# Attention denominators as 16 rows, spread by a matrix product, and a later place for ScalarE's exponential and gelu

**Profile.** One profiled execution on the slowest core, in us unless ns is written; L12 is line 12 of the kernel. 1 busy time (PEld: TensorE's weight loads), 2 busy tenths in 40 slices (PEclk: granted clock), 3 DMA queues, 4 the chain that ended last, 5 costly groups with the idle time before them and its releaser, 6 DMA issues.

```text
span 1152.9 us, 15879 instructions
## 1 busy us (share of the span) xinstructions
PE 924.3 (80%) x4698; PEld 582.4 (51%) x4725; DVE 784.5 (68%) x2683; ACT 310.9 (27%) x631; POOL 411.7 (36%) x481
## 2 busy tenths in 40 slices
PE   3899999946617988997997979979979799694606
PEld 1556565612202645655664656556647566473404
DVE  3543343132182667698997997989979989989891
ACT  1121211100000544125143152251342523525020
POOL 3022121036355235535445265355463622312000
PEclk9999999968859998898798798987988888877656
DMA  7521111287537004332333243333223400000000
GB/s 241 153 88 59 53 67 45 76 317 223 187 112 240 31 4 133 129 100 83 109 95 104 86 146 117 106 89 109 92 82 112 147 27 10 1 10 1 10 0 9
DMA packets 29962, 109.66 MB, mean 95 GB/s; under 512 B 4003, under 2 KB 7447, under 8 KB 28479
## 3 DMA queue, kind: packets, MB, share of 16 engines
q0 software_dynamic: 14400, 70.79, 19.5%
q1 hardware_dynamic: 14539, 37.18, 9.7%
q10 hardware_dynamic: 948, 0.79, 0.3%
HBM read 94.65 MB, written 14.08 MB: 94 GB/s over the span
## 4 chain that ended last, share of the span: by engine, by line
PE 59%; issue 12%; DVE 10%; ACT 7%; DMA 6%; POOL 4%; POOLq 1%; SPq 0%; DVEq 0%; ACTq 0%
PE ps L1244 10%; PE ps L1339 10%; PE ps L1113 10%; PE ps L1196 6%; DMA arena<-planes,islot 5%; PE ps L1279 4%; PE ps L1224 4%; PE ps L1138 3%; ACT arena L584 3%; PE ps L1347 3%; POOL arena L375 2%; PE ps L1288 2%; DVE arena L914 1%; DVE side L913 1%; DMA arena<-in_x 1%
## 5 line engine op out<-in xcount | busy, mean ns | idle before, releaser
L375 POOL DMA_INDIRECT arena<-planes,islot x180 | 209.8, 1166 | 84.4 <-issue 50.4
L1244 PE MATMUL ps<-wbig,xnT 128*125 128x512 f32 x320 | 148.1, 606 | 4.7 <-ACT xnT L537 4.7
L1196 PE MATMUL ps<-arena 128*128 128x512 bf16 x513 | 137.8, 407 | 3.2 <-issue 1.7
L1279 PE MATMUL ps<-knT,side 128*125 128x256 f32 x320 | 91.0, 435 | 55.6 <-ACT side L558 55.6
L1339 PE MATMUL ps<-arena 128*128 128x16 f16 (+1 forms) x1260 | 118.5, 243 | 20.8 <-issue 12.8
L1339 PEld LDWEIGHTS ps<-arena 128*128 128x128 f16 x1260 | 118.2, 232 | 25.9 <-issue 17.7
L1279 PEld LDWEIGHTS ps<-knT,side 128*125 128x125 f32 x320 | 67.6, 217 | 74.7 <-ACT side L558 58.0
L1244 PEld LDWEIGHTS ps<-wbig,xnT 128*125 128x125 f32 x320 | 59.6, 192 | 74.4 <-issue 66.8
L411 POOL TENSOR_TENSOR side<-side 128x500 f32<-128x500 f32 x40 | 42.3, 1058 | 137.3 <-ACT side L558 136.7
L332 POOL TENSOR_TENSOR rs<-rs,minus_half 125x2 f32<-125x2 f32 (+1 forms) x60 | 42.8, 714 | 132.1 <-DVE rs L702 110.2
L832 DVE TENSOR_TENSOR arena<-iotaN,ecol 128x768 f16 x30 | 27.4, 959 | 76.0 <-PE ps L1196 60.2
(11 more groups left out here) (215 smaller groups left out, 1611.1 us busy)
## 6 DMA issues: line engine op xcount, KB each, us to landing
wbig<-in_w_first SPq DMA_DIRECT2D x5, 1024.0 KB, 14.9
wbig<-in_w_ffn SPq DMA_DIRECT2D x5, 1024.0 KB, 13.7
planes<-arena SPq DMA_DIRECT2D x10, 375.0 KB
arena<-planes,islot POOLq DMA_INDIRECT x180, 4.7
R_kept<-arena SPq DMA_DIRECT2D x10, 250.0 KB
x_kept<-arena SPq DMA_DIRECT2D x10, 250.0 KB
q_kept<-arena SPq DMA_DIRECT2D x10, 250.0 KB
arena<-q_kept SPq DMA_DIRECT2D x10, 250.0 KB, 5.1
```

Of the source, the lines that this page charges most:

```text
L375: nc.gpsimd.indirect_dma_start(rows[:, u, :], None, planes[:, :], bass.IndirectOffsetOnAxis(ap=islot[:, s, u:u + 1], axis=0)).then_inc(row ...
L1196: last = nc.tensor.matmul(ps[:, 7, :], d_ap, rows[:, u, D * j:D * j + D], start=False, stop=False, skip_group_check=True)
L1244: nc.tensor.matmul(ps[0:T, j % 2, :], yT[:, k, :], WqT[:, j, k, :], start=(k == 0), stop=False)
L1279: last = nc.tensor.matmul(ps[0:T, 3 + h, NK * f:NK * f + NK], vT[:, f, h, :], knT[:, f, :], start=True, stop=True)
```

**Timings so far.**

| | before |
|---|---|
| median of 3 runs | 1159.55 us (1157.61 to 1162.73) |
| profiled execution, its own time | 1154.73 us |
| profiled execution, span | 1152.9 us |
| TensorE busy | 924.3 us (80%) |
| VectorE busy | 784.5 us (68%) |
| ScalarE busy | 310.9 us (27%) |
| GpSimd busy | 411.7 us (36%) |
| chain that ended last | TensorE 59%, issue 12%, VectorE 10%, ScalarE 7%, DMA 6%, GpSimd 4% |

**Reference program.**

```python
# _L0_mix_ref: linear attention, H = 16 heads of D = 32, EPS = 1e-15
q = relu(qkv[:, :, 0]).reshape(B, N, H, D)
k = relu(qkv[:, :, 1]).reshape(B, N, H, D)
v_pad = concatenate([v, ones_like(v[..., :1])], axis=-1)
vk = einsum('bnhc,bnhd->bhcd', v_pad, k)
vk_q = einsum('bnhd,bhcd->bnhc', q, vk)
proj_input = (vk_q[..., :-1] / (vk_q[..., -1:] + EPS)).reshape(B, N, C)
return proj_input @ proj_weight.T + proj_bias

# _L0_ffn_ref: 8 heads, 2 x 256 keys, top 16 of each and top 16 of the pairs
s0 = einsum('bshq,eq->bshe', l2norm(q0), l2norm(keys0))   # s1 likewise
sc0, ix0 = top_k(s0, K)                                   # sc1, ix1 likewise
cs = (sc0[..., :, None] + sc1[..., None, :]).reshape(b, s, H, K * K)
fs, pos = top_k(cs, K)
w = softmax(fs, axis=-1)
inner = einsum('bsd,bshkd->bshk', hidden_states, expert_down[fi])
act = gelu(inner)
out = einsum('bshk,bshko->bso', act * w, expert_up[fi])
```

**Patch.** The sums of the keys now stand in `Kc`, 128x4x16, whose 16 columns are the heads. The four denominator products of a tile accumulate in one 16x125 block, ScalarE copies that, and VectorE inverts it. A matrix of ones and zeros `Eh` (16x4x128), made once by transposing `Kc` before the key sums are multiplied in, lets four more products per tile (`spread`) repeat the inverted values over the channels in PSUM; VectorE multiplies the queries by them (`attend`) after the first head that it sorts in an iteration (h = 1) and no longer at the iteration's end. On TensorE `project` moves from ahead of the queries to behind the first scores, and ScalarE's `projection_out` likewise. ScalarE's exponential and gelu move behind the fourth scores' copy, the exponential first. In the prologue `spread` and `attend` follow each tile's denominators, and `sum_up(0)` moves ahead.

```diff
@@ -89,7 +89,7 @@
         qm = arena[:, 19560:20060].rearrange("p (g t) -> p g t", g=4)
         gnn = arena[0:T, 20072:20584]
         dp = arena[:, 20584:21096]
-        den, projS = dp[:, 0:4 * T].rearrange("p (g t) -> p g t", g=4), dp[0:T, :]
+        den, projS = dp[0:16, 0:T], dp[0:T, :]
         fs = arena[0:T, 21096:21224].rearrange("p (h r) -> p h r", h=H)
         posi = arena[0:T, 21224:21352].bitcast(U32).rearrange("p (h r) -> p h r", h=H)
         fi = arena[0:T, 21352:21480]
@@ -97,7 +97,7 @@
         rows = arena[:, 21736:26344].bitcast(BF16).rearrange("p (u c) -> p u c", u=GC)
         D1 = arena[:, 26344:27496].bitcast(BF16).rearrange("p (s u n) -> p s u n", s=RING, u=GC)
         icol = arena[:, 27496:27496 + NC + GROUPS_MAX * GC].bitcast(U32)
-        Kb = arena[:, 27832:28344].rearrange("p (g c) -> p g c", g=4)
+        Eh = arena[0:16, 27832:28344].rearrange("p (g c) -> p g c", g=4)
         bq3 = arena[0:65, 28344:29368].bitcast(BF16)
 
         wmem = side[:, 2548:3752]
@@ -146,6 +146,7 @@
         hT1 = sb("hT", [128, KC, T])
         hT = [hT1, side[:, 2048:2548].rearrange("p (k t) -> p k t", k=KC)]
         ksum = sb("ksum", [128, 4])
+        Kc = arena[:, 18320:18384].rearrange("p (g h) -> p g h", g=4)
         pin = xnT[:, 1, :, :]
         res = sb("res", [T, D])
         bmean = sb("bmean", [H, 1])
@@ -194,7 +195,8 @@
             sem, "xn_ready xh_ready xs_ready xnT_ps hT_ps xnT_ready hT_ready".split())
         mm_ready, p_out, r_out, k_out, v_out, q_out, kv_done = map(
             sem, "mm_ready p_out r_out k_out v_out q_out kv_done".split())
-        attn_ready = sem("attn_ready")
+        attn_ready, heads_tr, heads_out, inverted, den_spread = map(
+            sem, "attn_ready heads_tr heads_out inverted den_spread".split())
         p_high, p_middle, p_low, index_step = map(sem, "p_high p_middle p_low index_step".split())
         plane_stored = [sem(f"plane_stored{u}") for u in range(2)]
         rows_loaded = [sem(f"rows_loaded{u}") for u in range(GC)]
@@ -318,6 +320,9 @@
             step(nc.gpsimd.memset(bmask, 0.0))
             for b in range(4):
                 step(nc.gpsimd.memset(bmask[32 * b:32 * b + 32, 32 * b:32 * b + 32], 1.0))
+            step(nc.gpsimd.memset(Kc[:, :, :], 0.0))
+            for b in range(4):
+                step(nc.gpsimd.memset(Kc[32 * b:32 * b + 32, :, :].rearrange("p g h -> p (g h)")[:, b::20], 1.0))
             for ap, value in ((ones[:, :], 1.0), (minus_half[:, :], -0.5), (zero16[:, :], 0.0), (onesb[:, :], 1.0)):
                 step(nc.gpsimd.memset(ap, value))
             iota(iotaN[:, :], [[1, AW]])
@@ -524,7 +529,7 @@
 
             def denominators_out(m, bank=7):
                 act.wait_ge(den_ps, m + 1)
-                nc.scalar.activation(den, ps[:, bank, 0:4 * T].rearrange("p (g t) -> p g t", g=4), ACT.Copy,
+                nc.scalar.activation(den, ps[0:16, bank, 0:T], ACT.Copy,
                                      bias=EPS_DEN).then_inc(den_out, 1)
 
             def projection_out(m, bank=7):
@@ -593,10 +598,12 @@
                 act.wait_ge(exp_in, i + 1)
                 nc.scalar.activation(fs[:, :, :], fs[:, :, :], ACT.Exp).then_inc(exp_out, 1)
 
-            def scores(n, cur, p, m):
+            def scores(n, cur, p, m, n2):
                 affine(n, 0)
                 scores_out(n, 0, cur)
                 square(n, 2)
+                if n2 is not None:
+                    projection_out(n2)
                 if p is None and cur is not None:
                     spread_codes(cur, 0)
                     spread_codes(cur, 1)
@@ -616,12 +623,12 @@
                 if p is not None:
                     for q in range(4):
                         spread_codes(cur, q)
-                activate(n, p)
                 scores_out(n, 2, cur)
+                affine(n, 3)
+                scores_out(n, 3, cur)
                 if p is not None:
                     exponentials(cur)
-                affine(n, 3)
-                scores_out(n, 3, cur)
+                activate(n, p)
                 if m is not None:
                     sums_out(m)
                     denominators_out(m)
@@ -637,7 +644,7 @@
                 square(0, 1)
                 normalize(0, 0)
                 normalize(0, 1)
-                scores(0, None, None, None)
+                scores(0, None, None, None, None)
                 queries_in(1)
                 square(1, 0)
                 square(1, 1)
@@ -646,10 +653,8 @@
                 if n is not None:
                     normalize(n, 0)
                     normalize(n, 1)
-                if n2 is not None:
-                    projection_out(n2)
                 if n is not None:
-                    scores(n, i, p, m)
+                    scores(n, i, p, m, n2)
                 else:
                     finish(p)
                     for q in range(4):
@@ -795,6 +800,8 @@
                 for u in range(2):
                     iteration1(i2 * 2 + (u + 1), 1 - u)
             iteration1(NT - 1, 1, False)
+            dve.wait_ge(heads_tr, 1)
+            nc.vector.tensor_copy(Eh, ps[0:16, 1, :].rearrange("p (g c) -> p g c", g=4)).then_inc(heads_out, 1)
             dve.wait_ge(keys_tr, 1)
             nc.vector.tensor_copy(knT[:, :, :], ps[:, 7, :].rearrange("p (f e) -> p f e", f=2)).then_inc(knT_ready, 1)
 
@@ -803,8 +810,7 @@
                                     bmask[:, :].unsqueeze(1).to_broadcast([128, 4, 128]), ALU.mult)
             nc.vector.tensor_copy(ksum[:, :], ps[:, 6, 0:4]).then_inc(attn_ready, 1)
             dve.wait_ge(attn_ready, 1)
-            nc.vector.tensor_tensor(Kb[:, :, :], ksum[:, :].unsqueeze(2).to_broadcast([128, 4, 128]),
-                                    bmask[:, :].unsqueeze(1).to_broadcast([128, 4, 128]), ALU.mult)\
+            nc.vector.tensor_tensor(Kc[:, :, :], Kc[:, :, :], ksum[:, :].unsqueeze(2).to_broadcast([128, 4, 16]), ALU.mult)\
                 .then_inc(attn_ready, 1)
 
             dve.wait_ge(window_tr, 1)
@@ -848,12 +854,15 @@
                 nc.vector.scalar_tensor_tensor(out=gnn, in0=gnn, scalar=0.0, in1=xm, op0=ALU.max, op1=ALU.add)\
                     .then_inc(mean_out, 1)
 
-            def attend(m, need, done):
+            def invert(m):
                 dve.wait_ge(den_out, m + 1)
+                nc.vector.reciprocal(den, den).then_inc(inverted, 1)
+
+            def attend(m, bank=7):
+                dve.wait_ge(den_spread, m + 1)
                 dve.wait_ge(q_loaded, m * 16 + 16)
-                k = done(nc.vector.reciprocal(den, den))
-                need(k)
-                nc.vector.tensor_tensor(pin, qm, den, ALU.mult).then_inc(pin_ready, 1)
+                nc.vector.tensor_tensor(pin, qm, ps[:, bank, 0:4 * T].rearrange("p (g t) -> p g t", g=4), ALU.mult)\
+                    .then_inc(pin_ready, 1)
 
             def sum_up(m, need, done):
                 dve.wait_ge(proj_out, m + 2)
@@ -1015,7 +1024,7 @@
                 last.then_inc(onehot3, 1)
                 if ahead is not None:
                     add_neighbours(ahead, need, done)
-                    attend(ahead, need, done)
+                    invert(ahead)
 
             def apply_weights(p):
                 dve.wait_ge(W_ps, p + 1)
@@ -1044,22 +1053,23 @@
                 dve.wait_ge(iotas_ready, 1)
                 onehots(1)
                 add_neighbours(0, need, done)
-                attend(0, need, done)
+                invert(0)
+                attend(0, 5)
+                sum_up(0, need, done)
                 onehots(2)
                 clear_steps(count[0])
                 count[0] = 0
                 means_of_weights()
-                sum_up(0, need, done)
-                clear_steps(count[0])
-                count[0] = 0
                 center_weights((0, 1))
                 add_neighbours(1, need, done)
-                attend(1, need, done)
+                invert(1)
+                attend(1, 5)
                 norm_x1(0, True)
                 center_weights((2, 3))
                 sum_up(1, need, done)
                 add_neighbours(2, need, done)
-                attend(2, need, done)
+                invert(2)
+                attend(2, 5)
                 sort_scores(0, 0)
                 norm_x1(1)
                 for h in range(1, H):
@@ -1074,6 +1084,8 @@
                 for h in range(1, H):
                     if p is not None:
                         sort_scores(i, h)
+                    if p is not None and n2 is not None and h == 1:
+                        attend(n2)
                     if p is not None and h == 2:
                         apply_weights(p)
                 if n2 is not None:
@@ -1164,6 +1176,10 @@
             for n in range(4):
                 last = nc.tensor.transpose(ps[:, 7, 128 * n:128 * n + 128], keysN[:, n, :], ident[:, :])
             last.then_inc(keys_tr, 1)
+            pe.wait_ge(hT_ready, 4 * NT + 1)
+            for g in range(4):
```

(29 more changed lines are left out.)

**Effect.** The kernel now needs 2.9% more time.

| | before | after |
|---|---|---|
| median | 1158.58 us (1153.22 to 1162.73, 4 runs) | 1191.29 us (1188.67 to 1196.43, 4 runs) |
| profiled execution, span | 1152.9 us | 1194.6 us |
| ratio of the times, 95% interval | | 1.029 (1.0235 to 1.0346) |

The change makes the kernel 2.9% slower, about 33 us. The two profiled executions are 41.7 us apart, because that of before is one of the faster of its runs and that of after the slowest; the runs give the size of the loss and the traces show where it lies.

A forecast was written before the change was run, and what follows sets the result against it. TensorE was taken as the limit, nearly gapless except waiting for ScalarE's affine step. -3.4 + 1.4 = -2.0 us in eight iterations (-16), -1 in the first, +4 prologue: -13 us, 1147 us, 8 in 10 between 1137 and 1160.

The forecast's parts named there:

- The moved projection costs the same in its new place: On TensorE, the projection moved behind the first scores was claimed to cost the same there, so nothing was counted for it.
- The four spreading products: On TensorE right behind the expert weights: 1.13 us like the denominator products, counted as 1.4 us an iteration with the handover.
- ScalarE's 3.4 us: Gelu (1.78 us to the copy) and exponential (1.60 us to the affine step) leave the path; TensorE starts 3.4 us earlier.
- Everything behind moves with it: Rest of the neighbour sums, denominators, norms and next queries were claimed to move earlier with TensorE's 3.4 us.
- The prologue's +4 us: In the prologue TensorE waits for each inversion, three times about 1.5 us, counted as +4 us.
- The reciprocal and the later exponential: On VectorE: reciprocal from 3.27 to about 0.8 us, counted as nothing; exponential about 4 us later, a 1 to 2 us wait.
- The rival, VectorE as the limit: VectorE, waiting 3 us and more an iteration for spread values and exponential, becomes the limit: about 1166 us; slower given 0.09.

**Why the prediction was wrong.**

The forecast was 1147 us, 1% faster; the kernel became 2.9% slower (1191.29 us against 1158.58 us). In what follows, the first full iteration is the first that also finishes the output of a tile, six iterations from there on gather rows as well, the seventh does not, and iteration 0, ahead of them, finishes no output.

**The main cause: TensorE's path ahead of the first neighbour sums grew, by the moved projection and by the spreading products.** With the projection alone moved behind the first scores, the kernel took 1174.47 us against 1154.14 us (+1.4%). With the projection moved and the 16-row denominators, but ScalarE's order as before, it took 1197.23 us (+3.4%). ScalarE's new order alone took 1145.71 us (-0.8%). So the moved projection, forecast at nothing, cost 20.3 us; the new denominators, forecast at 15 us (1.4 us in each of eight iterations and 4 us in the prologue), cost 22.8 us on top of it; and ScalarE's order, forecast at 27 us of gain, gave 8.4 us alone. In the gathering iterations the first neighbour sums started at 24.0 us of the iteration before, 25.6 us with the projection moved and 27.2 us with the spreading products besides. GpSimd's gathers follow that point: the group issued next waits until the rows of the first sums are used, and the last one stands in GpSimd's list behind a step that waits for ScalarE's third affine step, and so for TensorE's products. In these kernels the last gather ended 35.0 to 35.3 us after the first sums had started, 3.6 us later in the changed kernel than before (62.7 against 59.1 us of the iteration). Four more spreading products in each full iteration of the changed kernel pushed both by another 2 us, with VectorE's release left as it was, and gave 1201.53 us (+4.4%).

**"The moved projection costs the same in its new place": this is the step that failed worst, by 20.3 us.** Its products did not get longer. What counts is what waits for it. Before, its copy out of PSUM ran while TensorE formed queries; behind the first scores the next thing on TensorE is the neighbour sum into the same PSUM bank, which must wait for the copy: 2.1 us passed between the end of the product ahead of it and the first neighbour product (in one iteration 760.9 to 763.0 us), where 0.5 us had passed before. In iteration 0 VectorE's sum waits for the same copy, and the rest of the selection of experts stands behind it: VectorE idled 5.8 us there with the projection alone moved, and 7.3 us in the changed kernel. With the projection left in its old place in iteration 0 only, the first full iteration started 5.0 us earlier, and the kernel took 1168.59 us against 1154.54 us (+1.2%). The order of a list was judged by the engine that holds it and not by who waits for the result.

**The four spreading products: counted at 1.4 us where 2.0 were measured, and more beside it.** The forecast took the 1.13 us of the denominator products, at full clock. Right behind the expert weights the granted clock is at 1.2 GHz, and the spreading products took 1.99 us. Before, the projection stood there and took 5.3 to 6.6 us where it takes 3.45 us at the full clock, so the slow stretch fell on it; now it falls on the spreading products, the transposes (1.02 us for 0.43) and the queries (5.57 us for 3.44). The granted clock of the stretches from the expert weights to the first sums, first of before, then of after (us; busy us of PE, PEld, DVE, ACT, POOL; PEclk):

```profile
710.20:733.50 23.30, 23.22 (x159) 17.47 (x161) 21.27 (x62) 5.18 (x13) 9.16 (x11) 0.78 0.42 136
```

```profile
735.30:762.80 27.50, 26.14 (x166) 19.66 (x166) 20.24 (x75) 6.07 (x17) 7.17 (x11) 0.75 0.27 86
```

Both are means of a part at 1.2 GHz and a part at 2.4 GHz. Of the six gathering iterations of before three had 0.78 and three 0.72, and those of after 0.75 or 0.76, so the mean clock of the stretch did not change clearly, but it now lies on a longer stretch and on more work. By the means of six iterations the projection lost 2.4 us there before; spreading products, transposes and queries lose 3.3 us now. With 1.0 us for the spreading products at full clock (an estimate, from the 1.02 us of the eight denominator instructions of as many columns; no iteration shows them at it) and 1.6 us for the open wait on the projection's copy (2.1 less 0.5), these 0.9 us make up the 3.4 us by which the first sums start later (24.0 to 27.5 us). The Trainium skill, "TensorE: Matmul & The Clock Gate", section "Part 1: The HAM clock gate", states that the engine's clock is halved by default and that activity releases it. The trace of the changed kernel agrees: in the prologue, after TensorE had stood still for 16.3 us, the eight spreading instructions took 2.06 us at a granted clock of 0.50, and the clock was 1.00 in queries further on (383.5 to 387.3 us). It shows one thing besides: within the expert weights the clock falls although TensorE does not stand still. In the kernel before the granted clock was 1.00 from 632.7 to 636.3 us and 0.50 from 636.4 to 649.9 us, with TensorE busy without a gap.

**ScalarE's 3.4 us: right as far as the fourth scores, and wrong behind them; this missed by about as much as the projection.** With that order alone the fourth scores came 3.5 us earlier in the iteration (53.4 against 56.9 us). "Everything behind moves with it" failed: the third group of neighbour sums needs rows whose gathers do not wait for ScalarE's fourth copy and so did not move. Before, the last gather ended at 59.1 us of the iteration, its rows landed at 63.0 us, and TensorE took them up at 64.0 us: 1.0 us to spare. With the new order alone they landed at 62.3 us, and TensorE took them up 0.13 us later in every one of the six iterations. So 1.6 us of the 3.5 arrived at the denominators (the 1.0 to spare, and 0.7 by which the rows landed earlier), and the iteration got 2.0 us shorter. In the changed kernel the last gather ended 3.6 us later than before and TensorE again took its rows up 0.13 us after their landing, so nearly all of the gain was spent waiting for them: with the new order the iteration took 81.0 us and without it 81.3. The clock has a part in that. In the two iterations of the changed kernel in which TensorE stood idle longest within the third group of sums (3.0 and 3.3 us) the granted clock behind the denominators was 0.74 and 0.66, in the other four 0.86 to 1.00. Without the new order TensorE stood idle 0.2 us there, but 6.4 us ahead of the fourth scores, and the clock behind the denominators was 0.86 in five of six, so the waits for rows are not the only ones that lower it.

**The prologue's +4 us: the size was right by luck.** The start of the first full iteration moved by 3.8 us when the denominators were changed with all else held. But the forecast had TensorE wait three times about 1.5 us for an inversion; it waited 2.9, 16.3 and 2.5 us, the second time because the inversion stands behind VectorE's work on the weights. These waits cost nothing in the end, as TensorE otherwise waited for gathered rows: behind the three tiles the kernel with the new denominators was at 369.5 us and the one without them at 370.6. The 3.8 us came later, in part from a lower clock: the next queries took 9.7 us instead of 7.6 (granted clock 0.77 against 1.00), and those of iteration 0 5.5 us instead of 3.8 (0.69 against 1.00).

**The reciprocal and the later exponential: right.** The reciprocal became 0.92 us for a forecast of 0.8. VectorE waited up to 1.5 us for the exponential, and it cost no more: with exponential and gelu in their old places the changed kernel was not faster (1.034 of before, against 1.029). The table loads of exponential and gelu, a part of the forecast's terms, took 1.28 us each in both kernels; the Trainium skill, "ScalarE: Activation LUTs", section "What ACT_TABLE_LOAD costs", has the same 1283 ns but adds a drain of about 1380 ns to each switch. No such gap stands in the timeline here, where gelu's table load began 0.02 us after the exponential had ended and the gelu as soon as the load had; here the measurement decides.

**The rival, VectorE as the limit: not in the gathering iterations.** There VectorE waits 5 us each for the spread values, where the forecast had 2, but from the first sums to the fourth scores the kernel with the new denominators needs 32.8 us, and the kernel before 32.9: the wait cost nothing. In the seventh iteration the rival was right: with the new denominators it took 71.9 us instead of 66.2, and the chain that ended last ran over VectorE for 44.0 us of it, from the spread values on, where it had run over TensorE for 55.6 us and not over VectorE at all. VectorE's wait was longest there (8.7 us). That this one wait is the reason was read from the traces and not tried, and the two engines are close there: with four more spreading products the chain ran over TensorE again and the iteration took 70.8 us.

What stays open: the 2% between the projection alone and the projection with the new denominators was not divided further than by the traces, in which the spreading products themselves are 2.0 us of an iteration. And how much ScalarE's order would give with faster gathers was tried in a kernel with a third of the gathers left out, but there exponential and gelu held up the copy of the neighbour sums (4.6 us an iteration), and it gained nothing (1106.06 us against 1102.81 us for the kernel before with the same gathers left out; the whole change took 1165.78 us there).

**What to carry to other kernels.**

Before an instruction is moved in one engine's list, write down every wait on its result, on all engines and in the first iteration too, and read what stands between its end and each of them; a product that is as long in its new place can still cost microseconds if its copy-out was covered in the old place and is not in the new one. When one wait is taken off a path, look for the next arrival behind it (here rows whose gathers another engine issues) and count only the slack between the two as gain. And work that is moved for free has to land in a shade that is long enough: exponential and gelu were free behind the fourth scores only as long as 4 us of other products stood there.

**What was not expected of the hardware.**

- VectorE's reciprocal went by columns per row, not by the number of values, as the forecast had taken it: 3.27 us for 128x500 and 0.92 us for 16x125, a quarter of the columns and 3.6 times shorter, with 32 times fewer values.
- The slow stretch behind the expert weights moved with whatever stood there: 5.3 to 6.6 us of projection, or 2.0 us of spreading, 1.0 us of transposes and most of 5.0 to 5.8 us of queries. Putting light products first there did not shorten it; the queries behind them were still slow. The fall comes within the expert weights, 126 products of 16 columns, with TensorE busy throughout.
- A gather of 128 rows is issued by GpSimd every 1.25 us at best and lands 4.6 us after the start of its issue; at six of them a group and three groups a tile the issue alone is 22 us and more of each iteration (an estimate: 18 times 1.25).
